# A graph layer on one core: the late part of the node stream taken bank by bank, and equal source atoms merged over a whole quad of edges

## The edit

- The main stage has 52 rounds instead of 50. 24 rounds with a quad have seven banks instead of eight, and three rounds of eight banks follow without a quad. A group may now begin in one round and end in the next; all counts go by bank.
- `find_equal` compares each of the four tiles with itself and all tiles before it in the quad: ten blocks of 128 columns instead of six. `merge` has ten 128x256 matmuls instead of six, seven of them ahead of bank 4's `add_lone` and three behind it, where three and three stood.
- The four accumulates of a quad go out behind one wait, that for the landing of the quad before; gathers and table looks follow in one block.
- The ring of gathered rows has 19 slots instead of 21, and the gathers are spread over 42 quads instead of 44.

```diff
@@ -17,9 +17,12 @@
 GR = GA * P
 GROUPS = -(-ATOMS // GR)
 OVERLAP = GROUPS * GR - ATOMS
-LATE = 2
-ROUNDS = QUADS + LATE // 2
-LIGHT = tuple(QUADS * (2 * i + 1) // (2 * LATE) for i in range(LATE))
+BANKS = GROUPS * 4
+FULL = 8
+LATE = 24
+ROUNDS = QUADS + LATE // FULL
+LIGHT = tuple(2 + (QUADS - 2) * (2 * i + 1) // (2 * LATE) for i in range(LATE))
+assert len(set(LIGHT)) == LATE and FULL * ROUNDS == BANKS + LATE
 
 LOW, HIGH = 256, 392
 LC = LOW // P
@@ -32,8 +35,8 @@
 ZERO_A = SUM_ROWS // P // ZERO_STEPS
 OUT_TRASH = -(-(ATOMS + 1) // P) * P
 OUT_ROWS = OUT_TRASH + 2 * QE
-XS, HS, XG, RN, EN = 4, 2, 21, 4, 2
-GATHER_QUADS = QUADS - 5
+XS, HS, XG, RN, EN = 4, 2, 19, 4, 2
+GATHER_QUADS = QUADS - 7
 AHEAD, LN = 5, 8
 ONE_HOTS = 4
 SETUP_AT = 120
@@ -97,14 +100,14 @@
             ("ones", [P, P], f32),
             ("high_i", [P, TILES], i32))
         msg = sb("msg", [P, 2, JT, F])
-        PAIR_W = 3 * P
+        EQ_W = 10 * P
         lone_row, filt_row, bo2_row, bf2_row, src_i = shared(
             ("lone_row", [P, F], f32),
             ("filt_row", [P, F], f32),
             ("bo2_row", [P, F], f32),
             ("bf2_row", [P, F], f32),
             ("src_i", [P, TILES], i32))
-        equal = sb("equal", [P, EN, 2 * PAIR_W])
+        equal = sb("equal", [P, EN, EQ_W])
 
         xs = sb("xs", [P, XS, GA, F])
         xg = sb("xg", [P, XG, JT, F])
...
@@ -265,16 +268,14 @@
         def by_span(tile):
             return tile.rearrange("p (s a) f -> p s (a f)", s=SPANS)
 
-        def groups_in(r):
-            return 1 if r in LIGHT else 2
-
-        def first_group(r):
-            return 2 * r - sum(1 for q in LIGHT if q < r)
+        def banks_in(r):
+            return FULL - 1 if r in LIGHT else FULL
+
+        def first_bank(r):
+            return FULL * r - sum(1 for q in LIGHT if q < r)
 
         def has_bank(r, n):
-            return n < 4 * groups_in(r)
-
-        assert first_group(ROUNDS) == GROUPS
+            return n < banks_in(r)
 
         @block.sync
         def _(sp):
...
@@ -340,7 +342,7 @@
                     sp.dma_start(group_rows(out, g), by_span(hs[:, g % HS])).then_inc(out_stored[g % HS], 16)
                     if g + XS < GROUPS:
                         load_x(g + XS)
-                    if g == first_group(r) and r + 2 < QUADS:
+                    if g == ended[0] and r + 2 < QUADS:
                         sp.wait_ge(filt1_done, r + 1)
                         load_attr(r + 2)
             for q in range(4, QUADS):
...
@@ -395,15 +397,15 @@
                 pool.indirect_dma_start(look_now[:, q % LN, j:j + 1], None, table[:, :], at(look_idx[:, t:t + 1])
                                         ).then_inc(looked[q % LN], 16)
 
-            def add_rows(q, w):
-                if w == 0:
-                    wait_alone(add_idx_made, q + 1)
-                wait_alone(rows_ready, 2 * q + w + 1)
-                if 2 * q + w > 0:
-                    wait_alone(added, (2 * q + w) * 32)
-                for j in (2 * w, 2 * w + 1):
-                    pool.indirect_dma_start(sums[:, :], at(add_idx[:, q % RN, j:j + 1]), row_now[:, q % RN, j], None,
-                                            compute_op=ALU.add).then_inc(added, 16)
+            def add_rows(q):
+                wait_alone(add_idx_made, q + 1)
+                if q:
+                    wait_alone(added, q * 64)
+                for w in range(2):
+                    wait_alone(rows_ready, 2 * q + w + 1)
+                    for j in (2 * w, 2 * w + 1):
+                        pool.indirect_dma_start(sums[:, :], at(add_idx[:, q % RN, j:j + 1]), row_now[:, q % RN, j], None,
+                                                compute_op=ALU.add).then_inc(added, 16)
 
             pool.wait_ge(weights_in[1], 16)
             for t in range(XG * JT):
@@ -414,14 +416,11 @@
                 look(t)
             pool.wait_ge(sums_zeroed, 16 * ZERO_STEPS)
             for q in range(QUADS):
-                gathers = range(gathers_by(q), gathers_by(q + 1))
-                looks = range(looks_by(q), looks_by(q + 1))
-                for w in range(2):
-                    add_rows(q, w)
-                    for t in gathers[2 * w:2 * w + 2]:
-                        gather(t)
-                    for t in looks[2 * w:2 * w + 2]:
-                        look(t)
+                add_rows(q)
+                for t in range(gathers_by(q), gathers_by(q + 1)):
+                    gather(t)
+                for t in range(looks_by(q), looks_by(q + 1)):
+                    look(t)
 
             for h in range(HS):
                 pool.wait_ge(out_stored[h], 16 * (GROUPS // HS))
...
@@ -692,16 +688,16 @@
                     pe.wait_ge(msg_ready, q + 1)
                 e, m = equal[:, q % EN], msg[:, q % 2]
                 rows = ps_f[:, :, :].rearrange("p k (a f) -> p (k a) f", f=F)
-                o, j = w * PAIR_W, 2 * w
-                pe.matmul(rows[:, j], e[:, o:o + P], m[:, j], start=True, stop=False)
-                pe.matmul(rows[:, j], e[:, o + P:o + 2 * P], m[:, j + 1], start=False, stop=True)
-                pe.matmul(rows[:, j + 1], e[:, o + 2 * P:o + 3 * P], m[:, j + 1], start=True, stop=True
-                          ).then_inc(merged, 1)
+                for j in (2 * w, 2 * w + 1):
+                    for i in range(j, JT):
+                        o = (i * (i + 1) // 2 + j) * P
+                        ins = pe.matmul(rows[:, j], e[:, o:o + P], m[:, i], start=(i == j), stop=(i == JT - 1))
+                ins.then_inc(merged, 1)
 
             for r in range(ROUNDS + 1):
                 if 1 <= r <= QUADS:
                     project(r - 1)
-                if r and has_bank(r - 1, 6):
+                if r:
                     add_lone(r - 1, 6)
                 if 1 <= r <= QUADS:
                     turn_row(r - 1)
...
@@ -795,20 +791,20 @@
             dve.tensor_copy(high_f[:, :], high_i[:, :]).then_inc(key_step, 1)
             dve.wait_ge(key_step, 2)
 
-            def stream_stats(q, h, half):
-                g = first_group(q) + h
-                dve.wait_ge(x_loaded[g % XS], 16 * (g // XS + 1))
-                for a in range(half * 4, half * 4 + 4):
-                    ins = dve.bn_stats(stats[:, q % 2, h * GA + a], xs[:, g % XS, a])
-                if h == 1 and half == 1:
+            def stream_stats(q, n):
+                bank = first_bank(q) + n
+                g, a = bank // 4, 2 * (bank % 4)
+                if bank % 4 == 0:
+                    dve.wait_ge(x_loaded[g % XS], 16 * (g // XS + 1))
+                for i in range(2):
+                    ins = dve.bn_stats(stats[:, q % 2, 2 * n + i], xs[:, g % XS, a + i])
+                if n == banks_in(q) - 1:
                     ins.then_inc(stats_made, 1)
 
             def edge_stats(q):
                 dve.wait_ge(gathered[q % XG], 64 * (q // XG + 1))
                 for j in range(JT):
-                    ins = dve.bn_stats(stats[:, q % 2, 2 * GA + j], xg[:, q % XG, j])
-                if groups_in(q) == 1:
-                    ins.then_inc(stats_made, 1)
+                    dve.bn_stats(stats[:, q % 2, 2 * GA + j], xg[:, q % XG, j])
 
             def small_done(q, n):
                 dve.wait_ge(small_step, q * 6 + n)
...
@@ -937,18 +932,12 @@
                     dve.wait_ge(merged, 2 * (q - EN + 1))
                 if q:
                     dve.wait_ge(spare_made, q)
-                for w in range(2):
-                    row = ps_a[:, 0, 2 * w * P:(2 * w + 2) * P]
-                    o, j = w * PAIR_W, 2 * w
-                    e = equal[:, q % EN]
-                    for i in range(2):
-                        c = q * JT + j + i
-                        at = o + i * P
-                        ins = dve.scalar_tensor_tensor(out=e[:, at:at + (i + 1) * P], in0=row[:, 0:(i + 1) * P],
-                                                       scalar=src_f[:, c:c + 1],
-                                                       in1=mask[:, 1 - i:2].rearrange("p a b -> p (a b)"),
-                                                       op0=ALU.is_equal, op1=ALU.mult,
-                                                       accum_out=cover[:, j + i:j + i + 1])
+                for i in range(JT):
+                    c, o = q * JT + i, i * (i + 1) // 2 * P
+                    ins = dve.scalar_tensor_tensor(out=equal[:, q % EN, o:o + (i + 1) * P], in0=ps_a[:, 0, 0:(i + 1) * P],
+                                                   scalar=src_f[:, c:c + 1],
+                                                   in1=mask[:, JT - 1 - i:JT].rearrange("p a b -> p (a b)"),
+                                                   op0=ALU.is_equal, op1=ALU.mult, accum_out=cover[:, i:i + 1])
                 ins.then_inc(covered, 1)
 
             def find_rows(q):
@@ -971,11 +960,12 @@
                                   ALU.mult).then_inc(msg_ready, 1)
 
             def combine(q, n):
```

(90 more changed lines are left out.)

## The program it belongs to

```python
# x (100000, 256), 25000 edges (src, dst), attr (25000, 64), weight (25000, 1)
h = relu(layernorm(x))
Wij = (ssp(attr @ Wf1 + bf1) @ Wf2 + bf2) * weight      # ssp(v) = softplus(v) - log 2
m = segment_sum((h @ W_in2f)[dst] * Wij, src, 100000)   # summed by source atom
out = x + h + ssp(m @ Wo1 + bo1) @ Wo2 + bo2
```

## Baseline

| stretch, us | PE | DVE | ACT | POOL | granted PE clock | DMA share | GB/s |
|---|---|---|---|---|---|---|---|
| 0 to 265 (setup, first rounds) | 215.03 | 248.17 | 134.59 | 204.48 | 0.95 | 0.99 | 322 |
| 265 to 900 (rounds) | 556.04 | 623.84 | 586.49 | 473.28 | 1.00 | 0.98 | 297 |
| 960 to 975 (round without a quad) | 9.61 | 7.83 | 9.64 | 7.48 | 0.89 | 0.50 | 107 |
| 985 to 1000 (last accumulates) | 0.00 | 0.00 | 0.00 | 6.21 | 0.50 | 0.39 | 42 |
| 1030 to 1413 (final stage) | 361.53 | 181.38 | 145.97 | 312.43 | 0.97 | 0.75 | 128 |

### One profiled run, no edit

How to read it: one execution, slowest core, us unless ns; L and a number is a source line. 1 busy time by engine, 2 the same in 40 slices (tenths; PEclk the granted TensorE clock), 3 DMA queues, 4 the chain that set the end, 5 groups by cost and what they waited for, 6 DMA issues and landing times.

```text
span 1413.3 us, 19159 instructions
## 1 busy us (share of the span) xinstructions
PE 1218.8 (86%) x5619; PEld 831.8 (59%) x5619; DVE 1128.2 (80%) x3437; ACT 942.7 (67%) x1867; POOL 1048.0 (74%) x804
## 2 busy tenths in 40 slices
PE   7878888889888888888888888884599999999993
PEld 2224566666666666666666666663376767666672
DVE  8998999999999999999999999993145545454542
ACT  0005899998999999999998999994243434344340
POOL 8877777777677777777777677754188888888886
PEclk9988999999999999999999999997799999999997
DMA  9999899998999999999998999994578787777765
GB/s 307 363 367 350 267 302 303 307 307 251 301 301 301 304 309 305 300 302 311 302 298 253 304 298 301 301 294 80 165 126 144 130 144 131 144 140 134 143 102 56
DMA packets 168873, 348.04 MB, mean 246 GB/s; under 512 B 20960, under 2 KB 105920, under 8 KB 168768
## 3 DMA queue, kind: packets, MB, share of 16 engines
q1 hardware_dynamic: 96640, 268.78, 55.8%
q0 software_dynamic: 72128, 78.02, 33.3%
HBM read 163.21 MB, written 183.53 MB: 245 GB/s over the span
## 4 chain that ended last, share of the span: by engine, by line
DVE 44%; POOL 23%; issue 15%; DMA 13%; PE 2%; ACT 1%; SPq 0%; DVEq 0%; POOLq 0%; ACTq 0%
POOL out_rows L434 19%; DVE stats L802 11%; DVE hs L978 10%; DMA segment_sums<-row_now,add_idx 9%; DVE stats L809 3%; DVE high_hot L858 3%; DVE edge_a L988 3%; DVE equal L947 3%; DMA xs<-in_x 3%; DVE msg L970 3%; DVE low_hot L857 3%; POOL segment_sums L405 2%; DVE edge_a L983 1%; POOL look_now L395 1%; POOL xg L385 1%
## 5 line engine op out<-in xcount | busy, mean ns | idle before, releaser
L475 ACT ACTIVATE ps_u<-xs,shift,rstd 128x256 f32<-128x256 f32 x784 | 406.4, 564 | 76.8 <-PE ps_u L631 47.6
L405 POOL DMA_INDIRECT segment_sums<-row_now,add_idx x196 | 314.8, 1606 | 143.4 <-DMA segment_sums<-row_now,add_idx 83.1
L434 POOL DMA_INDIRECT out_rows<-xg,out_idx x196 | 317.2, 1618 | 91.0 <-issue 62.7
L802 DVE BATCH_NORM_STATS2 stats<-xs 128x6 f32<-128x256 f32 x784 | 268.7, 409 | 3.7 <-DMA xs<-in_x 3.7
L978 DVE TENSOR_TENSOR hs<-ps_u,xs 128x512 f32<-128x512 f32 x392 | 258.3, 679 | 12.8 <-PE ps_u L636 12.7
L385 POOL DMA_INDIRECT xg<-in_x,dst_i x196 | 216.1, 1103 | 59.6 <-issue 58.0
L395 POOL DMA_INDIRECT look_now<-slot_table,look_idx x196 | 194.1, 990 | 62.1 <-issue 55.5
L636 PE MATMUL ps_u<-lone_parts,all_ones 128*128 128x512 bf16 x392 | 143.4, 386 | 69.0 <-ACT ps_u L475 66.1
L1061 DVE TENSOR_SCALAR edge_a<-edge_a 128x1024 f32<-128x1024 f32 x49 | 35.6, 727 | 195.9 <-ACT edge_a L560 195.9
L664 PE MATMUL ps_f<-wf_s,edge_a 128*128 128x256 f32 x784 | 182.3, 386 | 0.0
L760 PE MATMUL ps_u<-wo_s,edge_b 128*128 128x256 f32 x784 | 179.1, 382 | 2.4 <-DVE xg L1078 2.4
(11 more groups left out here) (131 smaller groups left out, 1919.9 us busy)
## 6 DMA issues: line engine op xcount, KB each, us to landing
xs<-in_x SPq DMA_DIRECT2D x98, 1024.0 KB, 8.3
out_rows<-hs SPq DMA_DIRECT2D x98, 1024.0 KB, 5.3
segment_sums<-zeros SPq DMA_DIRECT2D x5, 5280.0 KB, 48.3
row_now<-segment_sums SPq DMA_DIRECT2D x49, 528.0 KB, 3.8
attr<-in_attr_t SPq DMA_DIRECT2D x49, 128.0 KB
xg<-in_x,dst_i POOLq DMA_INDIRECT x196, 5.7
look_now<-slot_table,look_idx POOLq DMA_INDIRECT x196
segment_sums<-row_now,add_idx POOLq DMA_INDIRECT x196
```

The lines of the kernel that those rows point to most:

```text
L405: pool.indirect_dma_start(sums[:, :], at(add_idx[:, q % RN, j:j + 1]), row_now[:, q % RN, j], None, compute_op=ALU.add).then_inc(added, 16)
L434: pool.indirect_dma_start(out[:, :], at(out_idx[:, q % 4, j:j + 1]), f_out_rows[:, q % 4, j], None, compute_op=ALU.add).then_inc(out_added ...
L475: ins = act.activation(ps_u[:, k, bass.ts(i, F)], xs[:, g % XS, a], ACT.Relu, bias=shift[:, q % 2, c:c + 1], scale=rstd[:, q % 2, c:c + 1])
L802: ins = dve.bn_stats(stats[:, q % 2, h * GA + a], xs[:, g % XS, a])
```

## A guess before measuring

The prediction took VectorE to bound the rounds; 26 + 3 (small operations) + 42 + 5 (late PSUM exchange) - 29 - 3 = 44 us slower, 1458 us. Likeliest was 1454 us, the wait perhaps partly absorbed, range 1424 to 1470.

## On the chip

The kernel now needs 8.3% more time.

| | median, us | lowest to highest | executions |
|---|---|---|---|
| before | 1411.33 | 1406.47 to 1416.67 | 4 |
| after | 1528.91 | 1526.28 to 1530.03 | 4 |

The changed kernel takes 1.083 times the time of the kernel before (95% interval 1.0782 to 1.0877). The span of the profiled execution grew by 115.0 us, from 1413.3 to 1528.3.

What follows compares the result with a forecast made beforehand.

Steps and rivals of the forecast that it cites:

- the bank work is only moved: In the quads' rounds: 16 banks leave them and come back in the late rounds, with no term in the sum.
- the rival: In the follow-ups: whole-quad merge, four accumulates in a row, brings most of the loss; alone 1500 us or more; no chance given.
- 26 us for four more compares a quad: On VectorE: four more blocks per quad at 0.134 us each, 0.54 us, over 49 quads 26 us.
- 42 us for a wait at bank 4 behind four more matmuls: TensorE's merge pushes bank 4's add_lone 1.76 us later; VectorE stands about 0.85 us a quad, 42 us over 49.
- bank 4's 0.9 us: Before the change, bank 4's add_lone ends at 524.22 us, 0.9 us before VectorE takes up that bank.
- The gap at the end: Between VectorE's last combine and the final stage, where accumulates drain: 29 us, which the late banks can fill.
- The high clock at the start of the final stage: Final stage some 3 us shorter, starting with TensorE at a high clock instead of 0.50.
- The way in which the change was said to win: No new wait, gap just filled, tight late rounds, 9 us back: 1405 us; faster by over 0.5% had chance 0.14.

## Review

### Why the prediction was wrong

I forecast 1454 us, in a range of 1424 to 1470; the change took 1528.9 us. The direction was right; the largest cost was not in the sum.

**The main cause: a load of x that starts too late.** x has four slots of a group each, and a slot's next load is issued when the group's last bank is combined. With rounds of two whole groups that left 8.95 us (median) until the statistics read the slot of a round's second group, just over the 8.3 us of a load, and VectorE lost 3.7 us in the whole run. After a round of seven banks the groups end in mid-round, behind a combine that VectorE's fixed order puts closer to the statistics that want the freed slot: 6.3 us in one round read from the trace, and medians of 5.0 to 7.0 us for the groups that begin at bank 3, 5, 6 or 7 of a round. VectorE stood 2.79 us in that round, 65.1 us in all. With a fifth slot for x in the changed kernel, and nothing else of its order altered, these waits are gone and it takes 1467.9 us; with the same 24 banks made late as six whole groups it takes 1469.8 us. So some 60 of the 118 us are this wait. The sentence of the prediction that failed is that "the bank work is only moved": it counted VectorE's instructions and not the distance from the combine that frees a slot to the read that needs it. The whole-quad merge, the rival, is not behind it: the stream by banks alone, without the merge, waits 75.2 us for x and takes 1516.1 us.

**The merge cost about what was said, but not for its place ahead of bank 4.** The forecast was 26 us for four more compares a quad and 42 us for a wait at bank 4 behind four more matmuls, 68 us over 49 rounds. With the merge alone a round takes 18.4 us instead of 17.1, and the round behind the quads begins at 1023.0 us instead of 963.4, 60 us later. The compares came as read, 0.13 us a block. The wait was 0.6 us a quad, not 0.85: the forecast pushed bank 4's add_lone by the full 1.76 us of four matmuls, but before the change that matmul started at 523.83 us, behind a norm of ScalarE that ended at 523.77, and not right behind the merge. And the wait was no cost of the matmuls' place: with the add_lone moved up behind four of the seven matmuls the wait at bank 4 fell from 28.7 to 1.3 us, the one at bank 6 rose from 3.7 to 33.7 us, and the kernel took 1460.5 us against 1461.5 without that move. As the timelines read, what sets the round is a loop through two engines. TensorE goes from the message through merge and projection to bank 6's add_lone, and VectorE from that bank's combine through the compares and the next statistics to the next message. Timelines of TensorE and VectorE in the kernel with the merge alone:

```profile
503.65 0.38 PE L633 MATMUL ps_u<-lone_parts,all_ones 128*128 128x512 bf16 x1
...
512.45 1.21 DVE L961 TENSOR_TENSOR msg<-ps_f,edge_b 128x1024 f32<-128x1024 f32 x1
...
517.39 0.69 DVE L969 TENSOR_TENSOR hs<-ps_u,xs 128x512 f32<-128x512 f32 x1 [0.62 <-PE ps_u L633]
...
522.08 0.38 PE L633 MATMUL ps_u<-lone_parts,all_ones 128*128 128x512 bf16 x1
...
522.50 0.69 DVE L969 TENSOR_TENSOR hs<-ps_u,xs 128x512 f32<-128x512 f32 x1
```

The message is done at 513.66 us and bank 6's add_lone at 522.46 us, 8.8 us later; VectorE takes it up at once, at 522.50 us. From the same add_lone one round before, which ended at 504.03 us, the way back to the message takes the other 9.6 us. The same places in the kernel before, with ScalarE's norm of bank 4 and bank 5's add_lone:

```profile
520.88 1.20 DVE L970 TENSOR_TENSOR msg<-ps_f,edge_b 128x1024 f32<-128x1024 f32 x1
...
522.71 1.06 ACT L475 ACTIVATE ps_u<-xs,shift,rstd 128x256 f32<-128x256 f32 x2 [0.41 <-DVE hs L978]
...
525.77 0.39 PE L636 MATMUL ps_u<-lone_parts,all_ones 128*128 128x512 bf16 x1 [0.26 <-ACT ps_u L475]
...
529.45 0.38 PE L636 MATMUL ps_u<-lone_parts,all_ones 128*128 128x512 bf16 x1
...
530.13 0.69 DVE L978 TENSOR_TENSOR hs<-ps_u,xs 128x512 f32<-128x512 f32 x1
```

The message was done at 522.08 us, bank 6's add_lone at 529.83 us, 7.75 us later, and VectorE came for it at 530.13 us. The loop had 0.3 us of slack, less than bank 4's 0.9 us. On TensorE it grew by 1.05 us (8.80 less 7.75) and not by 1.76, since TensorE had stood for ScalarE in this stretch before; with 0.54 us of compares and less the slack that is the 1.3 us of a round. No run here shortens the loop itself: shown is that taking away the wait at bank 4 gives nothing, and the rest is read from these rows. The Trainium skill, in "FP8 and Floating Point Precision", section TensorE Precision Notes, says that true FP32 takes four passes through the array. By 4 x 256 columns at 2.4 GHz that is an estimate of 0.43 us; the trace has the matmuls 0.44 us apart at a granted clock of 1.00 and agrees.

**Work moved out of these rounds hardly shortened them.** The forecast set the 16 banks that leave the rounds with a quad off against the same 16 behind them. At VectorE's 1.3 us a bank that would be 21 us (an estimate: in the timelines a combine takes up 0.6 us and a bank's two statistics 0.7). With the merge and by whole groups, making 16 more banks late brought the end of the rounds with a quad forward by 2.3 us; in that run the second round also began 3.2 us later, so the rounds themselves gave 5.5 us. With the fifth slot a round with seven banks took 18.0 us against 18.4. That fits the loop, outside which a bank's statistics mostly lie, but is argued and not tested. Behind the quads the 16 banks cost 27 us (39.5 against 12.5).

**The gap at the end closed as forecast, but the late banks are not worth it.** Before, 28.8 us lay between the last combine and the final stage, for GpSimd ran behind and had four pairs of accumulates left. In the changed kernel the gap is gone (the last combine ends at 1118.8 us, the final stage starts at 1118.07), so the 29 us taken off for it were right. But the merge takes its share without any more late banks: with the whole-quad merge alone the gap is 13.5 us, and only this is left to set against the 27 us that 16 more banks cost behind the quads. Most of that share is not the grouping. With the accumulates put back to pairs in that kernel the gap is 16.3 us, with two pairs left instead of four: 12.5 us went with the longer rounds and 2.8 us with the grouping. That run took 3 us more, less than the 4.5 us between its own fastest and slowest execution.

**The high clock at the start of the final stage did not come.** 3 us were taken off because TensorE would be busy until then. In the late rounds it has one matmul for each bank and mostly waits for ScalarE: it was busy for 6.44 of the 18 us from 1100 to 1118, at a granted clock of 0.50, so 1.2 GHz, and add_lone took 0.61 us instead of 0.38. Windows of the changed kernel, busy us of PE, PEld, DVE, ACT and POOL, then the clock:

```profile
1100.00:1118.00 18.00, 6.44 (x12) 1.33 (x12) 11.16 (x28) 10.69 (x22) 0.00 (x0) 0.50 0.84 265
```

The final stage then took 410.2 us, against 410.3 before. The Trainium skill's page "TensorE: Matmul & The Clock Gate", section "Part 1: The HAM clock gate", has the idle array at half rate and the busy one at full, and the trace agrees with both levels.

**The account of the span**, 115.0 us: the merge alone 46.0 (1459.3 less 1413.3), 16 more late banks 10.1 (1469.4 less 1459.3), groups that end in mid-round 58.9 (1528.3 less 1469.4). Without the last term the change would have cost 56 us, where the forecast had 44, and the time would have been in its range. That this rest came so close is in part luck. In the run by whole groups the rounds with a quad took 57 us more (1020.7 less 963.4), where 68 for the merge less 21 for the banks is 47: the merge was put 8 us too high and the banks' leaving some 19 us too high. What stands behind the quads took 29 us more (39.5 instead of 10.7), as forecast. The way in which the change was said to win, 1405 us with the gap just filled and no new wait, did not come: the median of every kernel with the whole-quad merge was above 1460 us.

### What to carry to other kernels

When work is shifted by half a tile against its buffers, list for each ring the instruction that frees a slot and the one that reads its next content, and hold the distance against the transfer's time: a ring that was just deep enough (8.95 us for 8.3) stops being so though no byte more is moved. Before costing added instructions by the busiest engine, close the loop through all engines between two uses of one result, and take its least slack; moving a wait inside the loop gave nothing here, and taking away work outside it little. And before work is moved into an idle gap, ask how much of the gap the other parts of the change leave: here 13.5 of 28.8 us, for work that cost 27.

### What the hardware showed that was not expected

- The loads did not get slower: a load of x took 8.3 us in the median before and 8.1 us in the changed kernel, with four accumulates in a row on GpSimd's queue. The 65 us of waits come from when the loads are issued.
- A VectorE that is 98% busy (623.84 of 635 us) was, by the rows above, within 0.3 us a round of being bound by a loop with TensorE, which was 88% busy (556.04 us).
- TensorE fell to a granted clock of 0.50 in the late rounds while VectorE and ScalarE ran on, and its matmul of 512 columns took 0.61 us instead of 0.38.
